# Causal attention in periods of two pairs of heads instead of one

### Which function is being tuned?

```python
q = (queries @ Wq + bq).reshape(b, l, H, DK)   # b, l = 4, 256; H, DK = 16, 64
k = (keys @ Wk + bk).reshape(b, s, H, DK)      # s = 512
v = (values @ Wv + bv).reshape(b, s, H, DV)
scores = jnp.einsum('blhe,bshe->bhls', q, k)
causal = jnp.triu(jnp.ones((l, s), bool), k=1)
scores = jnp.where(causal[None, None], -jnp.inf, scores)
A = jax.nn.softmax(scale * scores, axis=-1)    # scale = 1/sqrt(64)
out = jnp.einsum('bhls,bshd->blhd', A, v).reshape(b, l, H * DV)
return out @ Wo + bo                           # x = x + this; queries = layernorm(x), keys = values = ctx_1024
```

### What does the change do?

The unit of a period becomes a **couple**, pairs 2m and 2m + 1 (m = 0 to 15, `COUPLES`). The matrix products, their shapes and their number stay. What moves:

- Bank 6 (`QV`) holds the q of a couple, one half each, and later the v of a couple; bank 7 (`KO`) the k of a couple, and later its values. q and v of one couple, and k and values, wait for each other to be taken.
- TensorE's period: turn the first pair, q and k of couple m + 3, turn the second pair, v of couple m + 1, scores of both pairs of couple m + 2, all four diagonal blocks, values of both pairs. At the end of a sequence the product with Wo stands in the place of v, and v behind the scores.
- VectorE takes the v of a couple in one instruction of 512 columns, and its values too. Its q waits for the q products alone, not for k.
- ScalarE makes the eight exponentials of couple m + 1 with the two turned heads between, and takes k of couple m + 3 as the last of its period. It waits for the k products themselves, no longer for VectorE's q.
- The scaling of pairs 0 and 1 goes from GpSimd to VectorE (`scale`, L454).
- Buffers: four pairs of q, sums and inverses instead of two, eight maxima instead of four; two turned pairs.

```diff
-    T, QK, O = (4, 5), 6, 7
-    V = T[1]
+    T, QV, KO = (4, 5), 6, 7
...
+    def half(self, bank, n):
+        return self.k.PS[:, bank, L * (n % 2):L * (n % 2) + L]
...
+        def qk_products(m):
+            if m:
+                pe.wait_ge(w.q_sb, 2 * m)
+            if m >= 2:
+                pe.wait_ge(w.v_sb, 2 * max(m - 2, 1))
+            for n in (2 * m, 2 * m + 1):
+                pe.matmul(self.half(self.QV, n), self.wq[:, n % 8 * P:n % 8 * P + P], k.yT[:, n // 8 * L:n // 8 * L + L],
+                          start=True, stop=True).then_inc(w.q_ps, 1)
+            if m:
+                pe.wait_ge(w.k_sb, 2 * m)
+            if m >= 4:
+                pe.wait_ge(w.nm, 2 * (m - 3))
+            for n in (2 * m, 2 * m + 1):
+                pe.matmul(self.half(self.KO, n), self.wk[:, n % 8 * P:n % 8 * P + P], k.ctxT[:, n // 8, 0:L],
+                          start=True, stop=True).then_inc(w.k_ps, 1)
...
+        def scores(m):
+            pe.wait_ge(w.q_sb, 2 * m + 2)
+            pe.wait_ge(w.k_sb, 2 * m + 2)
+            for n in (2 * m, 2 * m + 1):
+                if m:
+                    pe.wait_ge(w.ex, 4 * (n - 2) + 4)
...
+            for h, taken, done in ((0, w.pt_v, w.tr_v), (1, w.pt_a, w.tr_a)):
+                if n:
+                    pe.wait_ge(taken, 2 * n)
...
+        def v_products(m):
+            if m == 0:
+                pe.wait_ge(self.wvo_in, 64)
+                pe.wait_ge(w.q_sb, 4)
             else:
+                pe.wait_ge(w.q_sb, min(2 * m + 6, pairs))
+            if m + 2 >= self.COUPLES:
+                pe.wait_ge(w.v_sb, 2 * m)
+            if m > 4 and m % 4 == 1:
+                pe.wait_ge(self.x_add, m // 4 + 1)
+            for n in (2 * m, 2 * m + 1):
+                b, r = n // 8, n % 8
...
+        def values(m):
+            pe.wait_ge(w.v_sb, 2 * m + 2)
+            pe.wait_ge(w.k_sb, min(2 * m + 8, pairs))
+            if m + 3 >= self.COUPLES:
+                pe.wait_ge(w.nm, 2 * m)
+            pe.wait_ge(w.pt_v, 4 * m + 4)
+            pe.wait_ge(w.pt_a, 4 * m + 4)
...
+        qk_products(0)
         scores(0)
+        qk_products(1)
+        v_products(0)
         scores(1)
+        qk_products(2)
+        for m in range(self.COUPLES):
+            turn(2 * m)
+            if m + 3 < self.COUPLES:
+                qk_products(m + 3)
+            if m == self.COUPLES - 1:
+                out_product(B - 1, range(6), self.last_out())
+            turn(2 * m + 1)
+            ends = m >= 4 and m % 4 == 0
+            if ends:
+                pe.wait_ge(w.q_sb, min(2 * m + 8, pairs))
+                out_product(m // 4 - 1, range(8), (PS[:, self.QV, 0:P], PS[:, self.QV, P:L]))
+            elif m + 1 < self.COUPLES:
+                v_products(m + 1)
+            if m + 2 < self.COUPLES:
+                scores(m + 2)
+            if ends:
+                v_products(m + 1)
+            values(m)
+        out_product(B - 1, (6, 7), self.last_out())
...
+        def scale(n):
+            v.wait_ge(w.iv_few, n + 1)
+            for qt in range(QT):
+                for h in range(2):
+                    probs = self.probs(n, h)[:, self.COLS[qt]]
+                    scaled = v.tensor_scalar(probs, probs, self.inverse(n)[:, qt, h:h + 1], None, ALU.mult)
+            scaled.then_inc(w.iv, 1)
...
+        maximum(0)
+        maximum(1)
+        take_q(1)
...
         take_v(0)
+        for n in range(2):
+            invert(n)
+            scale(n)
         maximum(2)
+        maximum(3)
+        take_q(2)
...
+        for m in range(self.COUPLES):
+            if m:
+                take_values(m - 1)
+            take_turned(2 * m)
+            if m + 3 < self.COUPLES:
+                take_q(m + 3)
+            if m + 1 < self.COUPLES:
+                invert(2 * m + 2)
+            take_turned(2 * m + 1)
+            ends = m >= 4 and m % 4 == 0
+            if ends:
+                add_x(m // 4 - 1)
+            elif m + 1 < self.COUPLES:
+                take_v(m + 1)
+            if m + 1 < self.COUPLES:
+                invert(2 * m + 3)
+            if m + 2 < self.COUPLES:
+                maximum(2 * m + 4)
+                maximum(2 * m + 5)
+            if ends:
+                take_v(m + 1)
+        take_values(self.COUPLES - 1)
...
+        every = [(qt, h) for qt in range(QT) for h in range(2)]
+        for n in range(2):
+            for qt, h in every:
+                exponent(n, qt, h)
+            take_k(n + 1)
+        for m in range(self.COUPLES):
+            more = m + 1 < self.COUPLES
+            if more:
+                for qt, h in every[:3]:
+                    exponent(2 * m + 2, qt, h)
+            take_turned(2 * m)
+            if more:
+                exponent(2 * m + 2, *every[3])
+                for qt, h in every:
+                    exponent(2 * m + 3, qt, h)
+            take_turned(2 * m + 1)
+            if m + 3 < self.COUPLES:
+                take_k(m + 3)
...
-        for n in range(self.PAIRS):
+        for n in range(2, self.PAIRS):
```

More of the change, by code:

```diff
@@ L302, in tensor @@
     def tensor(self, pe):
[L303 to L322, removed]
-                for h in range(2):
-                    rows = slice(64 * h, 64 * h + 64)
-                    pe.matmul(PS[:, banks[h], self.COLS[qt]], w.qT[rows, n % 2, qt * P:qt * P + P], w.kT[rows, n % 2, 0:P * (qt + 1)],
-                              start=(qt == 0), stop=False)
-            for h in range(2):
-                diagonal = PS[:, banks[h], 0:4 * P].rearrange("p (a c) -> p a c", a=2)[:, :, 0:P]
-                mm = pe.matmul(diagonal, k.identb[:, :], k.trib[:, :].unsqueeze(1).to_broadcast((P, 2, P)), start=False, stop=True)
-            mm.then_inc(w.sc, 2)
+        k, w, PS, ident, pairs = self.k, self.w, self.k.PS, self.k.ident, self.PAIRS
@@ L332, in turn @@
         def turn(n):
             pe.wait_ge(w.iv, n + 1)
-            for h, done in ((0, w.tr_v), (1, w.tr_a)):
-                if h == 0 and n:
-                    pe.wait_ge(w.pt_v, 2 * n)
-                if h == 1:
-                    pe.wait_ge(w.v_sb, n + 1)
+            for h, taken, done in ((0, w.pt_v, w.tr_v), (1, w.pt_a, w.tr_a)):
+                if n:
+                    pe.wait_ge(taken, 2 * n)
                 for i in range(3):
@@ L355, in out_product @@
+        def out_product(b, part, banks):
+            pe.wait_ge(w.nm, 8 * b + part[-1] + 1)
             for qt in range(QT):
[L356 removed]
+                for r in part:
                     mm = pe.matmul(banks[qt], w.attT[:, r, qt * P:qt * P + P], self.wo[:, r, :], start=(r == 0), stop=(r == 7))
[L358 removed]
+            if part[-1] == 7:
                 mm.then_inc(w.out_ps, 1)
[L361 to L373 removed]
+        def values(m):
[5 more added lines that the diff above has]
+            pe.wait_ge(w.pt_a, 4 * m + 4)
+            for n in (2 * m, 2 * m + 1):
+                bank = self.half(self.KO, n)
+                for kt in range(2):
+                    for h in range(2):
+                        mm = pe.matmul(bank[64 * h:64 * h + 64, kt * P:L], w.v[:, m % 2, 2 * (n % 2) + kt, 64 * h:64 * h + 64],
+                                       self.turned(n, h)[:, kt * L:L + kt * P], start=(kt == 0), stop=(kt == 1))
+            mm.then_inc(w.av, 2)
```

161 lines of the change are left out of this document (46 added, 115 removed).

### What does the profiler show before the change?

The page is one execution under the profiler, slowest core; times in us unless marked ns, Lnnn a source line. Parts: engine busy times, 40 slices in busy tenths (PEclk is TensorE's granted clock), DMA queues, the critical chain, the costliest instruction groups (busy, mean ns, idle before and its releaser), DMA issues.

```text
span 1045.9 us, 17726 instructions
## 1 busy us (share of the span) xinstructions
PE 884.8 (85%) x6398; PEld 583.0 (56%) x6398; DVE 678.0 (65%) x2575; ACT 456.6 (44%) x1037; POOL 290.0 (28%) x267
## 2 busy tenths in 40 slices
PE   4999998899999999998989981666913499899998
PEld 3677776566766666666656560223402342677647
DVE  3656556776667666656656359999999654645352
ACT  4656556565556464644144453223322153213460
POOL 0757663078687776860000000000000000000000
PEclk9999999999999999999999996888755598959999
DMA  7820000000000000000000000000000000000000
GB/s 238 159 65 2 1 1 1 1 1 1 2 1 1 1 1 1 1 1 1 1 2 2 2 1 1 1 1 1 1 1 2 2 1 1 1 1 2 2 1 21
DMA packets 25480, 13.65 MB, mean 13 GB/s; under 512 B 13097, under 2 KB 23729, under 8 KB 25394
## 3 DMA queue, kind: packets, MB, share of 16 engines
q1 hardware_dynamic: 25394, 12.52, 4.9%
HBM read 11.99 MB, written 0.52 MB: 12 GB/s over the span
## 4 chain that ended last, share of the span: by engine, by line
PE 67%; DVE 26%; ACT 3%; issue 2%; DMA 1%; POOL 1%; DVEq 0%; SPq 0%; ACTq 0%; POOLq 0%
PE PS L596 6%; PE PS L573 6%; PE PS L564 6%; PE PS L1521 5%; PE PS L93 4%; DVE w_found L2074 4%; DVE w_R L2017 4%; PE PS L584 3%; PE PS L325 3%; PE PS L340 2%; PE PS L554 2%; PE PS L1581 2%; PE PS L371 2%; PE PS L1530 2%; DVE w_R L2015 2%; DVE w_found L2072 2%
## 5 line engine op out<-in xcount | busy, mean ns | idle before, releaser
L785 POOL TENSOR_SCALAR wide_probs<-wide_probs,wide_inv 128x512 f32<-128x512 f32 x124 | 191.6, 1562 | 103.7 <-DVE wide_inv L673 103.7
L748 ACT ACTIVATE wide_probs<-PS,wide_nmax 128x512 f32<-128x512 f32 x128 | 87.0, 686 | 92.7 <-DVE wide_nmax L663 92.6
L519 POOL TENSOR_SCALAR wide_probs<-wide_probs,wide_inv 128x256 f32<-128x256 f32 (+1 forms) x128 | 96.0, 769 | 64.2 <-DVE wide_inv L429 64.2
L93 PE MATMUL PS<-constants 128*128 128x256 f32 x326 | 90.3, 405 | 6.6 <-DVEq L98 6.6
L663 DVE TENSOR_REDUCE wide_nmax<-PS 128x2 f32<-128x1024 f32 x64 | 75.5, 1220 | 13.0 <-PE PS L564 13.0
L573 PEld LDWEIGHTS PS<-constants,wide_probs 128*128 128x128 f32 x512 | 57.2, 141 | 29.5 <-issue 28.8
L93 PEld LDWEIGHTS PS<-constants 128*128 128x128 f32 x326 | 59.1, 199 | 22.1 <-DVEq L98 9.0
L1852 PE MATMUL PS<-w_up_or_diagonal,constants 128*128 128x512 f32 (+2 forms) x44 | 29.8, 767 | 47.5 <-DVE w_up_or_diagonal L2008 47.5
L573 PE MATMUL PS<-constants,wide_probs 128*128 128x128 f32 x512 | 68.2, 276 | 1.1 <-DVE wide_pT L667 1.1
L483 ACT ACTIVATE wide_probs<-PS,wide_nmax 128x256 f32<-128x256 f32 (+1 forms) x128 | 53.1, 421 | 28.6 <-DVE wide_nmax L419 28.6
L667 DVE COPY wide_pT<-PS 128x512 f32<-128x512 f32 x64 | 44.3, 692 | 30.6 <-PE PS L573 28.2
(11 more groups left out here) (442 smaller groups left out, 1976.8 us busy)
## 6 DMA issues: line engine op xcount, KB each, us to landing
ctx_by_lane<-ctx_dram SPq DMA_DIRECT2D x4, 256.0 KB, 7.0
top_w<-L_ffn_W_dram SPq DMA_DIRECT2D x2, 512.0 KB
constants<-constants_dram SPq DMA_DIRECT2D x1, 679.0 KB, 5.6
x<-x_dram SPq DMA_DIRECT2D x1, 512.0 KB, 4.4
l0x_wq<-L_xattn_Wq_dram SPq DMA_DIRECT2D x1, 512.0 KB, 8.9
l0x_wk<-L_xattn_Wk_dram SPq DMA_DIRECT2D x1, 512.0 KB, 5.5
l0x_wv<-L_xattn_Wv_dram SPq DMA_DIRECT2D x1, 512.0 KB, 6.8
l0x_bv<-L_xattn_bv_dram SPq DMA_DIRECT2D x1, 512.0 KB, 4.7
```

The costliest lines, as they stand in the source:

```text
L93: pe.matmul(self.PS[:, bank, 0:2 * P].rearrange("p (a d) -> p a d", a=2), self.ident, self.ident.unsqueeze(1).to_broadcast((P, 2, P)), sta ...
L519: scaled = pool.tensor_scalar(probs, probs, self.inverse(n)[:, qt, h:h + 1], None, ALU.mult)
L748: act.activation(self.probs(n, qt, h), PS[:, self.S[qt][h], :], ACT.Exp, bias=w.nmax[:, (2 * n + qt) % 4, h:h + 1], accum_out=w.sums[:, n ...
L785: scaled = pool.tensor_scalar(probs, probs, self.inverse(n, qt)[:, h:h + 1], None, ALU.mult)
```

### How fast was the old version?

| | us |
|---|---|
| median of 3 runs | 1053.8 |
| the three runs | 1054.56, 1053.8, 1040.25 |
| the profiled execution | 1047.74 |
| its span, first to last instruction | 1045.9 |
| mean granted TensorE clock over the span | 0.909 of 2.4 GHz |
| TensorE busy in the span | 884.8 |
| VectorE, ScalarE, GpSimd busy in the span | 678.0, 456.6, 290.0 |

### What was predicted before the run?

TensorE was taken to set the causal stage's pace, with idle gaps at changes of array shape. Terms -9.9 - 2.3 + 2.2 + 0 = -10.0 us, from an average of 1049.1, gave 1039 us; range 1028 to 1051.

### What happened to the run time?

Run time went down by 0.94%.

The changed kernel takes 1033.45 us (median of 20 runs), the kernel before 1041.71 us (20 runs, the three known before among them). The ratio is 0.9906 with a 95% interval from 0.9879 to 0.9934: 9.8 us less, between 6.9 and 12.6. The ratio leaves out the slow runs, among them one of the changed kernel's, of 1466.2 us at a mean granted clock of 0.548; the medians over all runs, which lie 8.3 us apart, don't. That is a gain, and by the bound of 2% it counts as no change. The forecast was 1039 us and -10.0 us. The difference was met; the level was put 5.6 us too high, mainly because the four executions it started from average 1049.1 us, 7.4 over the median of the twenty.

A forecast was written before the change was run, and what follows sets the result against it.

The forecast's parts named there:

- the level: Whole kernel: 1039 us, reached from the 1049.1 us average of the four known executions.
- Gaps at changes of shape: TensorE in the causal stage: a couple costs 7.58 us where two pairs cost 8.20; 16 couples give -9.9 us.
- first rival: TensorE's gaps are paid per pair after all, so 16 x 0.62 is not saved: 1049 us, no change; chance 0.10.
- the second turning, behind k: TensorE, second turning of a couple: its gap bounded by nothing and 0.16 x 16 = 2.6 us; taken as nothing.
- Ends of sequences: Product with Wo no longer waits 0.77 us for k: -2.3 us, bounds -2.3 and 0.
- Start and last couples: Waits at the stage's start stay 3.8 us: 0; last three couples 3.9 us against 1.7: +2.2, between 0 and 4.
- GpSimd's lead running out: Last three couples: 5.84 us of TensorE is less than two scalings (5.96), costing 1.0 and 0.6 us.
- the copies of the last couples: Very last couple's copies, and 512 columns of values ahead of the last product: another 1.7 us.
- The clock at the start: Low granted clock from 28 to 33 us may recur never, once or twice: 0, with 1.7 us to either side.
- The others keep up: VectorE, GpSimd and ScalarE fit into 7.58 us a couple; no wait added in the steady part, none charged.
- VectorE's room for q: VectorE in a steady couple: v needs q gone at 3.10 us, leaving 0.34 us of room.
- rival 2: VectorE's chain, a ring with 0.3 us of room, becomes the pace: couple 8.59 us, kernel 1055 us; chance 0.08.

The follow-up runs named there:

- the second execution of the kernel before: Kernel before, unchanged, profiled once more: 1041.8 us, span 1040.0, causal stage 155.65 us.
- the three kernels that put changes back: Changed kernel with each pair's diagonals behind its own scores, second pair's diagonals between the values, or both: couples of 7.89, 7.84 and 8.05 us against 7.59.
- three copies of q: Changed kernel with VectorE taking q three more times into a spare buffer in every couple: couple 8.48 us, 1047.11 us, ratio to before 1.0027.
- the kernel with one copy more: Changed kernel with VectorE taking q once more into a spare buffer in every couple: couple 7.70 us, stage length 146.96 us, 1027.88 us in one run.

### Why was the prediction right, step by step?

The account is against the second execution of the kernel before, which had no low clock in the stage: -11.2 us.

- **Gaps at changes of shape: -9.9 forecast, -9.8 measured.** A couple is 0.61 us shorter in each of the nine steady couples, and as much is in each of the three at ends; the other four are taken alike, which no row shows. The mechanism is shown by the three kernels that put changes back. What the prediction's first rival called open, whether the 0.21 of the scores lies at their edge or inside, the single starts settle: half of it in their first multiplication, half behind their last. That the second turning, behind k, has no gap was my choice between 0 and 0.16 us per couple, and 0.66 us is the bare price.
- **Ends of sequences: -2.3 forecast, -3.1 measured** (three times 12.80 - 11.16 - 0.61 = 1.03). 0.77 of each is the wait for k. The rest, 0.26, lies in pieces of about 0.1: the product with Wo takes 3.66 us by starts instead of 3.77, and the diagonals 0.44 instead of the 0.54 of a steady couple, since v follows and not the values.
- **Start and last couples: 0 and +2.2 forecast, together +1.7 measured** (what is left of -11.2). The two can't be told apart by times, since q and k of a couple went from the stage's end to its start; by the waits they are -0.6 and +1.9, and 0.4 is in no wait. The forecast of GpSimd's lead running out was 1.0 and 0.6 us, of which 0.7 came; against that the copies of the last couples cost 2.3 us of waits (1.4 and 0.9) where 1.7 was forecast. That the sum of the waits, 3.6, lies near the forecast's 3.9 is in part luck.
- **The clock at the start: chance, as allowed for.** Two executions of the kernel before differ by 1.6 us there, and neither profile of the changed kernel lost it in that place. One with three copies of q lost it a little later, so that the changed order is safe from it isn't shown.
- **The others keep up.** VectorE's room for q was forecast as 0.34 us, to v's multiplications; to these it is 0.45 (75.08 to 75.53). What counts is the 0.34 to v's weight load, a step that the forecast left out, so the equal number is luck. The chain ahead of q has more room than forecast: VectorE idles 0.33 us there in a steady couple. ScalarE has 1.5 us, where 1.3 was forecast. (By its own terms rival 2 makes the kernel 2% slower from a lateness of about 2.4 us on, not 2.7; nothing else rests on that.)
- **The sum** is -10.0 against -11.2 in the stage and -9.8, between -6.9 and -12.6, in the ratio. That it hits the -9.8 so closely is luck: the terms missed the stage by 1.2 us, and the whole time tells no better than 3. The weakest number was the level, 1039, as said above.

What stays open is why the 11.2 us do not show in every pair of profiles: the two first spans differ by 9.3 us, those of the second executions by 11.9. The next section has the size of what disturbs them. No run fixed the clock of the stages behind. Open is also what TensorE does at a change of shape, and why scores cost more to begin than masks.

### What carries over to other kernels?

Where TensorE is full by the profile, compare each group's time by starts with the price per column of a group that has nothing to wait for: what was left over here sat at the edges where the shape of the array changes, and ordering two units of work so that equal shapes stand together pays for the change once. Then follow each wait back to where the waited-for step stands in its engine's order: k at the end costs nothing and 0.4 us a couple in the middle, with the same work. A change that is worth 1% is to be read in its stage, which repeated to 0.01 us here, and not in the whole time: the kernel with one copy more, whose stage is 2.5 us longer, took 1027.88 us in its one run, 5.6 under the changed kernel's median.

### What did the runs show of the hardware beside this?

**The stages behind differ by more than the change.** Both profiles of the changed kernel have the same length of the causal stage, 144.48 us, and spans that differ by 8.5. The stretches behind, in the first:

```profile
400.00:600.00 200.00, 187.38 (x1498) 123.50 (x1498) 110.31 (x201) 85.17 (x147) 38.21 (x29) 0.94 0.00 1
...
800.00:1030.00 230.00, 202.86 (x1627) 127.54 (x1612) 120.94 (x445) 78.03 (x120) 0.00 (x0) 0.88 0.01 2
```

and in the second:

```profile
400.00:600.00 200.00, 185.68 (x1518) 122.65 (x1514) 110.05 (x201) 86.69 (x149) 38.11 (x28) 0.96 0.00 1
...
800.00:1030.00 230.00, 198.90 (x1572) 127.55 (x1570) 117.13 (x411) 76.54 (x118) 0.00 (x0) 0.92 0.01 3
```

The granted clock is 0.94 and 0.88 in the one, 0.96 and 0.92 in the other: the stretches at the lower level, 1.2 GHz, fall differently from run to run, with the same program. (The stretches are cut at fixed times, so that they don't hold quite the same instructions.)

**A longer GpSimd instruction beside VectorE's addition.** In the kernel before, the scalings of the first pairs, 128 columns each, take 795 ns in the mean (25 to 32 us), one of them 1372 and the fastest 598; in the changed kernel, from 34 to 145 us, the mean is 607.

The long one lies where VectorE added bo to x, two operands in on-chip memory, from 28.05 to 29.24 us: it started at 28.34. In the second execution it is 1370 ns long again, and starts 0.29 us behind the same addition, with TensorE's clock granted in full. The Trainium skill, SBUF — State Buffer, SBUF: two separate sides, has a VectorE instruction with two such operands hold the ports that it shares with GpSimd for its whole length; the rows agree in kind, though the scaling ended 0.47 us behind the addition, less than its own 0.60, and no run here was made to test it.
